# A routed expert layer: gathers five tiles ahead, scatters that wait only where a new expert opens, and a tile's expert read one tile earlier

## The chip, the cores and the metric

The kernel runs on one core of a Trainium2 chip. The metric is the device time of one execution in microseconds; three runs were timed. One further execution was recorded by the hardware profiler, and all trace times below are from it. Its span runs from the first to the last instruction.

## The reference, cut to what matters

The whole computation is two transformer layers over x of shape 4 x 512 x 512 (2,048 tokens of width 512). Only its last part is touched by the change: a mixture of 8 experts, two per token.

```python
probs = softmax(xf @ gate_weight.T + xf @ gate_delta.T)
routing_weights, selected = top_k(probs, 2)
routing_weights = routing_weights / routing_weights.sum(-1, keepdims=True)
gup = einsum('th,eho->teo', xf, gate_up_proj) + 2 * lora(xf)     # 8 experts, width 2 * 256
gates, h = split(gup, 2)
out = einsum('tei,eih->teh', silu(gates) * h, down_proj) + 2 * lora(h)
y = sum over the two selected experts of routing_weight * out
x = x + tanh(g_ffn[1]) * y
```

The kernel computes each token only for its two experts. The tokens of an expert are laid out in tiles of 128; an expert's last tile is filled up with tokens of weight zero. On these inputs the router of the reference sends 200, 950, 1141, 188, 361, 489, 452 and 315 tokens to the experts, which is 2, 8, 9, 2, 3, 4, 4 and 3 tiles, 35 in all. The program always walks `NT` = 39 tiles; the last four have weight zero throughout.

## The kernel before

The earlier stages (context, first feed-forward layer, attention) are not touched. `stage_route` normalises the tokens, writes them and their routing weights to the DRAM tensor `tokens` (520 floats a row), starts `out` with the residual, and makes the plan in SBUF: `K.ids` (which 128 token rows a tile takes), `K.owner` (which expert's weight column counts) and `K.tile_plan` (the expert number of each tile, then for each expert the count of tiles up to its end). The plan's last steps are a chain between VectorE and TensorE (`plan` of both engines, L1885 and L1994).

`stage_experts` then walks the 39 tiles, with a program written out for each engine:

- GpSimd (POOL): `gather(j)` is an indirect DMA of a tile's 128 rows of `tokens` into one of three buffers `xg`; `scatter(j)` is an indirect DMA that adds the tile's result `y` (three buffers) to the rows of `out`. Before the loop gathers 0 to 2 are issued, and in step j of the loop `gather(j + 3)` and then `scatter(j)`. A token has two experts, so two tiles of different experts can add to the same row: the scatter waits until the one before it has landed, always (L2102).
- TensorE (PE): in step j `turn_h(j)` (2 transposes), `turn_x(j + 2)` (4 transposes, waits for the gathered tile), `owner(j + 1)` (a register load of the tile's expert from `K.tile_plan`, a wait until that expert's weights are in, the slot number), `up(j + 1)` (12 matmuls), `down(j)` (6 matmuls).
- ScalarE (ACT) and VectorE (DVE) split the transposed tiles into two parts, make silu and the gated product, and ACT's `weigh(j)` (L2141) writes `y` with the routing weight; from tile 3 on it waits until the scatter that used the same buffer has landed.
- SyncE (SP): the expert weights stand in a ring of three slots of 3 MB. The load of expert e + 3 starts when the last tile of expert e is through `down`, and after the load before it (L2082 to L2086).

Gathers and scatters are issued from one queue (software), the weight loads from another (hardware); both use the core's 16 DMA engines.

Of the kernel before, what the change touches and what calls it, by code (L numbers as in the profile page):

```python
# [21 lines left out]
P = 128  # L22
# [1537 lines left out]
def stage_route(K, gate_t, lora_a, lora_b_t, expert_w, tokens, out):  # L1560
# [4 lines left out]
    with ExitStack() as ctx:  # L1565
# [43 lines left out]
        below16, ones16 = sb("r_below16", [P, P], BF16), sb("r_ones16", [P, P], BF16)  # L1609
        heads16, earlier16 = sb("r_heads16", [P, P], BF16), sb("r_earlier16", [P, P], BF16)  # L1610
        number16 = sb("r_number16", [P, 2], BF16)
        mask4 = sb("r_mask4", [P, 4])
        upto16 = sb("r_upto16", [P, 2, E], BF16)

# [131 lines left out]
        def _(dve):  # L1746
# [138 lines left out]
            def plan():  # L1885

                dve.wait_ge(chosen_made.sem, chosen_made.at(B - 1))
                for h in range(2):
                    ins = dve.tensor_copy(members16[:, h, :].rearrange("p (e c) -> p e c", e=4),
                                          before[:, TT, 4 * h:4 * h + 4].unsqueeze(2).to_broadcast([P, 4, 32]))  # L1890
                ins.then_inc(members_made.sem, 1)
                dve.wait_ge(counted.sem, counted.at(0))
                settle(dve.tensor_scalar(count_i[:, :], p_r[:, 128:130], float(P - 1), None, ALU.add))
                settle(dve.tensor_scalar(count_i[:, :], count_i[:, :], 7, None, ALU.logical_shift_right))
                dve.tensor_scalar(count16[:, :], count_i[:, :], 1.0, None, ALU.max).then_inc(count_made.sem, 1)
                settle(dve.tensor_scalar(count_f[:, :], count_i[:, :], 1.0, None, ALU.max))
                for h in range(2):
                    ins = dve.tensor_scalar(past[:, h:h + 1], mem[:, :], count_f[:, h:h + 1], 1024.0, ALU.is_ge,
                                            ALU.mult)
                settle(ins)  # L1900
                dve.wait_ge(firsts_made.sem, firsts_made.at(0))
                dve.tensor_copy(K.tile_plan[0:1, NT:NT + E], p_r[0:1, 140:140 + E])
                dve.tensor_scalar(limit[:, 0:1], p_r[:, 134:135], 4096.0, None, ALU.add)
                dve.tensor_tensor(limit[:, 1:2], p_r[:, 134:135], not_last[:, :], ALU.add)
                for h in range(2):
                    ins = dve.scalar_tensor_tensor(first_tile[:, h:h + 1], p_r[:, 132 + h:133 + h], mem[:, 0:1],
                                                   past[:, h:h + 1], ALU.add, ALU.add)
                settle(ins)
                for h in range(2):
                    dve.tensor_scalar(used[:, h, :], col[:, 0:NT], first_tile[:, h:h + 1], None, ALU.is_equal)  # L1910
                    dve.tensor_scalar(used16[:, h, :], col[:, 0:NT], first_tile[:, h:h + 1], None, ALU.is_equal)
                    ins = dve.tensor_scalar(picked[:, h, :], col[:, 0:NT], limit[:, h:h + 1], None, ALU.is_ge)
                settle(ins)
                for h in range(2):
                    for e in range(4):
                        dve.tensor_scalar(owner16[:, h, e, :], used[:, h, :], mask4[:, e:e + 1], None, ALU.mult)
                settle(dve.tensor_tensor(picked[:, :, :], picked[:, :, :], used[:, :, :], ALU.add))
                dve.tensor_scalar(picked16[:, :, :], picked[:, :, :], weight[:, 0:1], None,
                                  ALU.mult).then_inc(used_made.sem, 1)
                dve.wait_ge(owners_made.sem, owners_made.at(0))  # L1920
                dve.tensor_copy(K.ids[:, :], p_n[0][:, 0:NT])
                dve.tensor_copy(K.owner[:, :, :].rearrange("p e j -> p (e j)"), p_n[1][:, 0:E * NT])
                settle(dve.tensor_copy(K.tile_plan[0:1, 0:NT], p_n[2][0:1, 0:NT]))
# [22 lines left out]
        def _(pe):  # L1946
# [47 lines left out]
            def plan():  # L1994
# [18 lines left out]
                          start=True, stop=True)  # L2013
                for h in range(2):
                    pe.matmul(p_n[2][0:1, 0:NT], number16[:, h:h + 1], used16[:, h, :], start=h == 0, stop=h == 1)
                pe.wait_ge(plan_made.sem, plan_made.at(0))
                for h in range(2):
                    ins = pe.matmul(p_n[0][:, 0:NT], table16[:, h, :], picked16[:, h, :], start=h == 0, stop=h == 1)
# [23 lines left out]
def stage_experts(K, expert_w, tokens, out):  # L2042
# [3 lines left out]
    with ExitStack() as ctx:  # L2046
        sb, ps = K.scope(ctx)
        IT = I // P
        xg = sb("e_x", [P, 3, ROW])
        xt_hi, xt_lo = sb("e_xt_hi", [P, 2, KT, P], F32R), sb("e_xt_lo", [P, 2, KT, P], F32R)  # L2050
        silu = sb("e_silu", [P, I])
        h = sb("e_h", [P, 2, I])
# [6 lines left out]
        p_ht = ps("e_ht")  # L2059
        p_y = [ps(f"e_y{n}") for n in range(2)]  # L2060

        x_in = [Signal(K, f"e_x_in{n}", unit=16) for n in range(3)]
        x_turned = Signal(K, "e_x_turned")
        xt_hi_made = Signal(K, "e_xt_hi_made")
        xt_lo_made = Signal(K, "e_xt_lo_made")
# [7 lines left out]
        picked = Signal(K, "e_picked")  # L2073
        weighed = Signal(K, "e_weighed")
        y_out = Signal(K, "e_y_out")
        y_stored = Signal(K, "result_added", unit=16)
        block = ctx.enter_context(K.nc.Block())

        @block.sync
        def _(sp):  # L2080
            for e in range(SLOTS, E):
                last = sp.value_load(K.tile_plan[0:1, NT + e - SLOTS:NT + e - SLOTS + 1], min_val=1, max_val=NT)  # L2082
                sp.wait_ge(y_made.sem, last)
                sp.wait_ge(K.ring_in.sem, K.ring_in.at(e - 1))
                sp.dma_start(f32(K.ring[:, e % SLOTS, :, :, :]).rearrange("p h c n -> p (h c n)"),
                             expert_w[e].rearrange("p h c n -> p (h c n)")).then_inc(K.ring_in.sem, 16)  # L2086
            sp.wait_ge(y_stored.sem, y_stored.at(NT - 1))

        @block.gpsimd
        def _(pool):  # L2090
            def gather(j):
                if j >= 3:
                    pool.wait_ge(x_turned.sem, x_turned.at(j - 3))
                    pool.wait_ge(weighed.sem, weighed.at(j - 3))
                pool.indirect_dma_start(xg[:, j % 3, :], None, tokens,  # L2095
                                        bass.IndirectOffsetOnAxis(ap=K.ids[:, j:j + 1], axis=0)
                                        ).then_inc(x_in[j % 3].sem, 16)

            def scatter(j):
                pool.wait_ge(y_out.sem, y_out.at(j))  # L2100
                if j:
                    pool.wait_ge(y_stored.sem, y_stored.at(j - 1))  # L2102
                pool.indirect_dma_start(out, bass.IndirectOffsetOnAxis(ap=K.ids[:, j:j + 1], axis=0), y[:, j % 3, :],  # L2103
                                        None, compute_op=ALU.add).then_inc(y_stored.sem, 16)

            for j in range(3):
                gather(j)
            for j in range(NT):
                if j + 3 < NT:
                    gather(j + 3)  # L2110
                scatter(j)
            pool.wait_ge(y_stored.sem, y_stored.at(NT - 1))

        @block.scalar
        def _(act):
# [20 lines left out]
            def weigh(j):  # L2136
                act.wait_ge(y_made.sem, y_made.at(j))
                act.wait_ge(weighed.sem, weighed.at(j))
                if j >= 3:
                    act.wait_ge(y_stored.sem, y_stored.at(j - 3))  # L2140
                act.activation(y[:, j % 3, :], p_y[j % 2][:, :], ACT.Copy,  # L2141
                               scale=weight[:, j % 2:j % 2 + 1]).then_inc(y_out.sem, 1)

# [12 lines left out]
        def _(dve):  # L2156
# [16 lines left out]

            def pick(j):

                dve.wait_ge(x_in[j % 3].sem, x_in[j % 3].at(j // 3))
                dve.tensor_tensor(picks[:, j % 2, :], xg[:, j % 3, D:ROW], K.owner[:, :, j],
                                  ALU.mult).then_inc(picked.sem, 1)

            def weigh(j):  # L2180
# [22 lines left out]
        @block.tensor  # L2203
        def _(pe):
            def turn_x(j):
                pe.wait_ge(x_in[j % 3].sem, x_in[j % 3].at(j // 3))
                if j >= 2:
                    pe.wait_ge(xt_lo_made.sem, xt_lo_made.at(j - 2))
                for k in range(KT):
                    ins = pe.transpose(p_x[j % 2][:, k * P:(k + 1) * P], xg[:, j % 3, k * P:(k + 1) * P],  # L2210
                                       K.ident[:, :])
                ins.then_inc(x_turned.sem, 1)

# [28 lines left out]

            def owner(j):

                e = pe.value_load(K.tile_plan[0:1, j:j + 1], min_val=0, max_val=E - 1)
                pe.wait_ge(K.ring_in.sem, e * 16 + 16)
                return e % SLOTS

            turn_x(0)
            turn_x(1)  # L2250
            slot = owner(0)
            up(0, slot)
            for j in range(NT):
                turn_h(j)
                if j + 2 < NT:
                    turn_x(j + 2)
                if j + 1 < NT:
                    following = owner(j + 1)
                    up(j + 1, following)
                down(j, slot)  # L2260
                slot = following


def flamingo_kernel(nc, a, out):
# [4 lines left out]
    with ExitStack() as ctx:  # L2269
# [26 lines left out]
        K.ring_in = Signal(K, "e_weights_in", unit=16)  # L2296
        K.ids = sb("e_ids", [P, NT], U32)
        K.owner = sb("e_owner", [P, E, NT])
        K.tile_plan = sb("e_tile_plan", [1, NT + E], I32)
        stage_route(K, a["gate_t"], a["L1_ffn_gate_lora_A"], a["gate_b_t"], expert_w, tokens, out)  # L2300
        stage_experts(K, expert_w, tokens, out)

# [31 lines left out]
```

## Time and profile before

| | us |
|---|---|
| median of three timed runs | 1936.45 (1934.0 to 1938.38) |
| profiled execution, its time | 1929.96 |
| span of the profiled execution | 1928.1 |
| first gather is issued (the expert tiles begin) | 1620.07 |
| first scatter, last scatter are issued | 1638.94, 1916.73 |

So some 308 of 1928 us belong to the stage that the change touches; a row below that names an `e_` tile is of this stage. The time of the profiled execution lies 1.86 us above its span.

### The profile page before, as it was taken

The page shows a single profiled execution, that of the slowest core. Times are in us where ns is not written, and L with a number is a line of the kernel's source. Part 1 is how long each engine was busy: PE and PEld are TensorE (multiplying, and loading weights), DVE is VectorE, ACT ScalarE, POOL GpSimd, SP SyncE. Part 2 cuts the span into 40 slices and gives each one's busy share as a digit, 9 for nine tenths or more (in the row PEclk, how much of TensorE's full clock was granted, in tenths as well). Part 3 has the DMA queues.
Part 4 walks back from the last instruction along what each step waited for, and adds up shares of the span by engine and source line. Part 5 has one row for each costly group of instructions (what it writes and reads, how often), then busy time and mean ns, then how long its engine had stood idle before and what let it go on. Part 6 is the DMA issues. An engine that isn't in the chain of part 4 may idle for free. (4 is left out here: it accounts for less than half of the span.)

```text
span 1928.1 us, 27650 instructions
## 1 busy us (share of the span) xinstructions
PE 1612.1 (84%) x8502; PEld 1336.3 (69%) x8502; DVE 1198.8 (62%) x2600; ACT 816.8 (42%) x1719; POOL 503.7 (26%) x392
## 2 busy tenths in 40 slices
PE   5577648999896999999999999999999434777785
PEld 4456536676674888888888888888888323555564
DVE  7677738665643777777777777777777655222121
ACT  3344343454442655555555555555554221222122
POOL 3667711443420200211011200121000000333232
PEclk8798878999997999999999999999999756989898
DMA  3233140455541010011001010010000441555643
GB/s 131 109 131 152 54 169 24 157 184 180 175 148 55 1 45 22 22 44 44 22 9 34 22 44 22 22 44 22 12 9 12 175 181 39 137 138 133 196 74 59
DMA packets 76304, 156.69 MB, mean 81 GB/s; under 512 B 9984, under 2 KB 26752, under 8 KB 73936
## 3 DMA queue, kind: packets, MB, share of 16 engines
q1 hardware_dynamic: 67504, 135.28, 20.4%
q0 software_dynamic: 8736, 20.61, 5.6%
q8 instruction: 33, 0.54, 0.1%
q14 instruction: 31, 0.25, 0.0%
HBM read 95.25 MB, written 60.62 MB: 81 GB/s over the span
## 5 line engine op out<-in xcount | busy, mean ns | idle before, releaser
L1263 POOL TENSOR_TENSOR q_rs<-q_ms,power 128x4 f32<-128x4 f32 x64 | 75.2, 1175 | 711.2 <-DVE q_ms L1380 711.2
L1329 ACT ACTIVATE prob<-p_s,a_bias,q_rs 128x512 f32<-128x512 f32 x256 | 199.3, 778 | 36.4 <-DVE a_bias L1392 36.2
L1337 ACT ACTIVATE pt_hi<-p_t 128x512 fp32r<-128x512 f32 x256 | 152.8, 597 | 66.8 <-PE p_t L1498 66.8
L1385 DVE TENSOR_REDUCE neg_max<-p_s 128x1 f32<-128x512 f32 x256 | 174.5, 682 | 1.7 <-PE p_s L99 1.7
L1406 DVE TENSOR_TENSOR pt_lo<-p_t,pt_hi 128x512 fp32r<-128x512 f32 x256 | 174.6, 682 | 0.8 <-ACT pt_hi L1337 0.8
L1498 PE MATMUL p_t<-ident,prob 128*128 128x128 f32 x1024 | 153.6, 272 | 0.5 <-DVE prob L1401 0.5
L97 PE MATMUL p_o<-pt_hi,v_in 128*128 128x256 f32 x512 | 153.8, 300 | 0.1
L1375 DVE SCALAR_TENSOR_TENSOR q_lo<-p_q,qw,q_hi 128x512 fp32r<-128x512 f32 x64 | 48.0, 751 | 167.4 <-ACT q_sq L1323 167.4
L99 PE MATMUL p_o<-pt_hi,v_in 128*128 128x256 f32 x512 | 143.0, 279 | 0.0
L98 PE MATMUL p_o<-pt_lo,v_in 128*128 128x256 f32 x512 | 142.4, 278 | 0.0
L1498 PEld LDWEIGHTS p_t<-ident,prob 128*128 128x128 f32 x1024 | 122.8, 141 | 19.3 <-DVE prob L1401 1.8
L1401 DVE TENSOR_SCALAR prob<-prob,a_inv 128x512 f32<-128x512 f32 x256 | 128.2, 501 | 0.0
L1320 ACT ACTIVATE q_hi<-p_q,qw 128x512 fp32r<-128x512 f32 x64 | 44.0, 688 | 178.4 <-PE p_q L99 178.4
L1419 DVE SCALAR_TENSOR_TENSOR x<-p_q,gates,x 128x512 f32 (+1 forms) x128 | 96.1, 751 | 34.3 <-PE p_q L99 31.8
L97 PE MATMUL p_s<-k_in,q_hi 128*128 (+1 forms) x256 | 117.2, 458 | 0.0
L1087 PE MATMUL f_y<-w2q,h_hi 128*128 128x512 f32 x256 | 103.5, 404 | 11.6 <-DVE h_lo L950 11.6
L1066 PE MATMUL p_h<-xt_hi,w1q 128*128 128x512 f32 x256 | 102.9, 402 | 10.8 <-DVE w1q L906 10.8
L2103 POOL DMA_INDIRECT out<-e_y,e_ids x39 | 61.8, 1586 | 183.2 <-ACT e_y L2141 121.9
L950 DVE TENSOR_TENSOR h_lo<-f_act,h_hi 128x512 fp32r<-128x512 f32 x64 | 51.4, 805 | 92.4 <-ACT h_hi L1025 92.4
L97 PE MATMUL p_q<-wo_hi,o_hi 128*128 128x512 f32 x256 | 102.0, 398 | 3.6 <-DVE x L1419 3.5
L97 PE MATMUL p_q<-xt_hi,wq_hi 128*128 (+1 forms) x256 | 100.9, 394 | 3.1 <-DVE wq_lo L1368 3.1
L1067 PE MATMUL p_h<-xt_lo,w1q 128*128 128x512 f32 x256 | 102.4, 400 | 0.0
(329 smaller groups left out, 4388.8 us busy)
## 6 DMA issues: line engine op xcount, KB each, us to landing
e_ring<-experts_split SPq DMA_DIRECT2D x8, 3072.0 KB, 12.1
experts_split<-f_w_hi SPq DMA_DIRECT2D x48, 256.0 KB, 3.2
experts_split<-f_early SPq DMA_DIRECT2D x48, 256.0 KB, 3.3
keys_split<-k_out SPq DMA_DIRECT2D x4, 2048.0 KB, 6.4
values_split<-v_out SPq DMA_DIRECT2D x4, 2048.0 KB, 11.3
f_early<-in_L_ffn_gate_up_proj SPq DMA_DIRECT2D x32, 256.0 KB, 2.9
k_in<-keys_split SPq DMA_DIRECT2D x16, 512.0 KB, 4.9
v_in<-values_split SPq DMA_DIRECT2D x32, 256.0 KB, 2.8
```

What stands on the lines that cost most here:

```text
L97: pe.matmul(out, lhs_hi, rhs_hi, start=start, stop=False)
L98: pe.matmul(out, lhs_hi, rhs_lo, start=False, stop=False)
L99: return pe.matmul(out, lhs_lo, rhs_hi, start=False, stop=stop)
L1066: pe.matmul(p_h[f % 2][:, :], w, K.xt_hi[:, k, cols], start=k == 0, stop=False)
L1067: ins = pe.matmul(p_h[f % 2][:, :], w, K.xt_lo[:, k, cols], start=False, stop=k == KT - 1)
L1087: pe.matmul(p_y[t][:, :], h_hi[:, f % 2, rows], w2q[:, f, :], start=f == 0, stop=False)
L1329: act.activation(prob[:, u % 4, :], p_s[u % 4][:, :], ACT.Exp, bias=bias[:, u:u + 1], scale=q_rs[:, u // TT % 2, u % TT:u % TT + 1], accum ...
L1337: act.activation(pt_hi[:, u // 2 % 2, :, (u % 2) * P:(u % 2 + 1) * P], p_t[u % 2][:, :].rearrange("p (t n) -> p t n", t=TT), ACT.Copy).the ...
L1385: dve.tensor_reduce(neg_max[:, u:u + 1], p_s[u % 4][:, :], AX.X, ALU.max, negate=True).then_inc(max_made.sem, 1)
L1401: dve.tensor_scalar(prob[:, u % 4, :], prob[:, u % 4, :], inv[:, u:u + 1], None, ALU.mult).then_inc(p_made.sem, 1)
L1406: dve.tensor_tensor(pt_lo[:, u // 2 % 2, :, (u % 2) * P:(u % 2 + 1) * P], p_t[u % 2][:, :].rearrange("p (t n) -> p t n", t=TT), f32(pt_hi[ ...
L1498: ins = pe.transpose(p_t[u % 2][:, t * P:(t + 1) * P], prob[:, u % 4, t * P:(t + 1) * P], K.ident[:, :])
```

## The change

Four things change. There are five `xg` buffers with five semaphores, so step j issues `gather(j + 5)`. Scatters have one semaphore for each of the three `y` buffers, and `scatter(j)` waits for the two scatters before it only if a bit of the plan says that tile j is the first of its expert (or one of the unused tiles at the end); the scatter three back is always waited for. The bit is a third row of `K.tile_plan`, made in the route stage by one copy and one combined operation on VectorE and two small matmuls; POOL loads it into a register for each tile and waits on a number computed from it. PE loads the expert of tile j + 2 before `down(j)`, and only waits and computes the slot before `up`.

```diff
+                dve.tensor_copy(tiles[:, :], p_r[:, 134:135])
...
+                dve.scalar_tensor_tensor(K.tile_plan[0:1, NT + E:2 * NT + E], col[0:1, 0:NT], tiles[0:1, 0:1],
+                                         p_n[2][0:1, 64:64 + NT], ALU.is_ge, ALU.add)
...
+                for h in range(2):
+                    pe.matmul(p_n[2][0:1, 64:64 + NT], heads16[:, 0:1], used16[:, h, :], start=h == 0, stop=h == 1)
...
-        xg = sb("e_x", [P, 3, ROW])
+        AHEAD = 5
+        xg = sb("e_x", [P, AHEAD, ROW])
...
-        y_stored = Signal(K, "result_added", unit=16)
+        y_stored = [Signal(K, f"result_added{n}", unit=16) for n in range(3)]
+        def landed(eng, j):
+            eng.wait_ge(y_stored[j % 3].sem, y_stored[j % 3].at(j // 3))
...
+            def scatter(j):
+                opens = pool.value_load(K.tile_plan[0:1, NT + E + j:NT + E + j + 1], min_val=0, max_val=1)
                 if j >= 3:
+                    landed(pool, j - 3)
+                for n in range(max(j - 2, 0), j):
+                    if n < 3:
+                        landed(pool, n)
+                    else:
+                        pool.wait_ge(y_stored[n % 3].sem, opens * 16 + y_stored[n % 3].at(n // 3 - 1))
+                        pool.sem_inc(K.apart, 1)
                 pool.wait_ge(y_out.sem, y_out.at(j))
-                if j:
-                    pool.wait_ge(y_stored.sem, y_stored.at(j - 1))
...
-            for j in range(3):
+            for j in range(AHEAD):
                 gather(j)
             for j in range(NT):
-                if j + 3 < NT:
-                    gather(j + 3)
+                if j + AHEAD < NT:
+                    gather(j + AHEAD)
                 scatter(j)
...
             turn_x(1)
-            slot = owner(0)
+            slot = ready(owner(0))
             up(0, slot)
+            following = owner(1)
             for j in range(NT):
                 turn_h(j)
                 if j + 2 < NT:
                     turn_x(j + 2)
                 if j + 1 < NT:
-                    following = owner(j + 1)
-                    up(j + 1, following)
+                    next_slot = ready(following)
+                    up(j + 1, next_slot)
+                if j + 2 < NT:
+                    following = owner(j + 2)
                 down(j, slot)
-                slot = following
+                slot = next_slot
```

## Rows read from the trace of the kernel before

**Rows 1.** The page: chain that ended last, by engine and line, shares of the span.
```profile
DMA 10%; issue 3%; PE 2%; POOL 0%; ACT 0%; POOLq 0%; DVE 0%; ACTq 0%
```
**Rows 2.** The same chain in order of time: start us, duration us, what.
```profile
1638.94 4.66 DMA out<-e_y,e_ids
1643.65 0.54 issue
1644.40 11.98 DMA out<-e_y,e_ids
...
1670.37 4.54 DMA out<-e_y,e_ids
1674.95 2.35 issue
...
1768.58 11.43 DMA out<-e_y,e_ids
...
1911.69 4.29 DMA out<-e_y,e_ids
1916.02 0.71 issue
1916.73 1.55 POOL out L2103
```
**Rows 3.** Timeline of POOL; in brackets idle time before, and what ended it.
```profile
1638.94 1.64 POOL L2103 DMA_INDIRECT out<-e_y,e_ids  x1 [10.96 <-ACT e_y L2141]
1640.89 1.00 POOL L2095 DMA_INDIRECT e_x<-tokens,e_ids  x1 [0.30 <-issue]
...
1664.97 1.59 POOL L2103 DMA_INDIRECT out<-e_y,e_ids  x1 [4.95 <-ACT e_y L2141]
1666.86 0.99 POOL L2095 DMA_INDIRECT e_x<-tokens,e_ids  x1 [0.30 <-issue]
1670.37 1.59 POOL L2103 DMA_INDIRECT out<-e_y,e_ids  x1 [2.52 <-ACT e_y L2141]
```
**Rows 4.** Waits in the expert stage: who for whom, us, times, longest us.
```profile
PE e_x L2210 <- DMA e_x<-tokens,e_ids: 57.1, 24, 6.6
POOL out L2103 <- DMA out<-e_y,e_ids: 49.1, 6, 10.0
PE e_g L97 <- issue: 7.8, 23, 0.4
```
**Rows 5.** Timeline of all engines around tiles 0 and 1.
```profile
1636.99 0.42 DVE L2166 TENSOR_TENSOR e_h<-e_g,e_silu 128x256 f32<-128x256 f32 x1 [2.42 <-ACT e_silu L2127]
...
1637.97 0.69 ACT L2141 ACTIVATE e_y<-e_y,e_weight 128x512 f32<-128x512 f32 x1 [1.01 <-PE e_y L99]
1637.99 0.60 PE L2210 MATMUL e_x<-ident,e_x 128*128 128x128 f32 x4
...
1638.60 0.19 PEld L97 LDWEIGHTS e_g<-e_ring,e_xt_hi 128*128 128x128 f32 x1 [0.24 <-issue]
...
1642.12 0.42 DVE L2166 TENSOR_TENSOR e_h<-e_g,e_silu 128x256 f32<-128x256 f32 x1 [1.97 <-ACT e_silu L2127]
```
**Rows 6.** The gather's line (L2095): time from issue to landing.
```profile
DMA to landing us min/median/max: 3.4/4.2/10.8
```
**Rows 7.** Timeline of SP: weight loads; the first row merges all five.
```profile
1643.09 169.02 SPq L2085 DMA_DIRECT2D e_ring<-experts_split  x5
...
1767.29 0.33 SPq L2085 DMA_DIRECT2D e_ring<-experts_split  x1
...
1787.28 0.32 SPq L2085 DMA_DIRECT2D e_ring<-experts_split  x1
```
**Rows 8.** The page: weight loads, median us from issue to landing last.
```profile
e_ring<-experts_split SPq DMA_DIRECT2D x8, 3072.0 KB, 12.1
```
**Rows 9.** Groups of instructions by line: busy us, mean ns, then idle before.
```profile
L1906 DVE SCALAR_TENSOR_TENSOR r_first_tile<-r_r,r_mem,r_past 128x1 f32<-128x1 f32 x2 | 0.3, 196 | 0.0
...
L2015 PE MATMUL r_n<-r_used,r_number 128*1 128x39 bf16 x2 | 0.2, 194 | 0.0
```
**Rows 10.** Windows: stretch, busy us of PE, PEld, DVE, ACT, POOL; clock, DMA share, GB/s.
```profile
1643.00:1702.00 59.00, 44.49 (x195) 33.57 (x193) 13.50 (x40) 15.51 (x33) 20.58 (x16) 0.94 0.54 130
...
1868.00:1900.00 32.00, 26.66 (x120) 20.05 (x120) 8.46 (x25) 9.20 (x20) 12.87 (x10) 1.00 0.47 86
```

More of the change, by code:

```diff
@@ L1611, in stage_route @@
         number16 = sb("r_number16", [P, 2], BF16)
+        tiles = sb("r_tiles", [P, 1])
         mask4 = sb("r_mask4", [P, 4])
@@ L2060, in stage_experts @@
         p_y = [ps(f"e_y{n}") for n in range(2)]
-        x_in = [Signal(K, f"e_x_in{n}", unit=16) for n in range(3)]
+        x_in = [Signal(K, f"e_x_in{n}", unit=16) for n in range(AHEAD)]
         x_turned = Signal(K, "e_x_turned")
@@ L2086, in _ @@
                              expert_w[e].rearrange("p h c n -> p (h c n)")).then_inc(K.ring_in.sem, 16)
-            sp.wait_ge(y_stored.sem, y_stored.at(NT - 1))
+            for j in range(NT - 3, NT):
+                landed(sp, j)
         @block.gpsimd
@@ L2091, in gather @@
             def gather(j):
-                if j >= 3:
[L2093 to L2099, printed above, removed]
+                if j >= AHEAD:
+                    pool.wait_ge(x_turned.sem, x_turned.at(j - AHEAD))
+                    pool.wait_ge(weighed.sem, weighed.at(j - AHEAD))
+                pool.indirect_dma_start(xg[:, j % AHEAD, :], None, tokens,
+                                        bass.IndirectOffsetOnAxis(ap=K.ids[:, j:j + 1], axis=0)
+                                        ).then_inc(x_in[j % AHEAD].sem, 16)
+            def scatter(j):
+                opens = pool.value_load(K.tile_plan[0:1, NT + E + j:NT + E + j + 1], min_val=0, max_val=1)
+                if j >= 3:
+                    landed(pool, j - 3)
[5 more added lines that the diff above has]
+                        pool.sem_inc(K.apart, 1)
                 pool.wait_ge(y_out.sem, y_out.at(j))
-                if j:
-                    pool.wait_ge(y_stored.sem, y_stored.at(j - 1))
                 pool.indirect_dma_start(out, bass.IndirectOffsetOnAxis(ap=K.ids[:, j:j + 1], axis=0), y[:, j % 3, :],
-                                        None, compute_op=ALU.add).then_inc(y_stored.sem, 16)
-            for j in range(3):
+                                        None, compute_op=ALU.add).then_inc(y_stored[j % 3].sem, 16)
+            for j in range(AHEAD):
                 gather(j)
             for j in range(NT):
-                if j + 3 < NT:
-                    gather(j + 3)
+                if j + AHEAD < NT:
+                    gather(j + AHEAD)
                 scatter(j)
-            pool.wait_ge(y_stored.sem, y_stored.at(NT - 1))
+            for j in range(NT - 3, NT):
+                landed(pool, j)
         @block.scalar
@@ L2139, in weigh @@
                 if j >= 3:
-                    act.wait_ge(y_stored.sem, y_stored.at(j - 3))
+                    landed(act, j - 3)
                 act.activation(y[:, j % 3, :], p_y[j % 2][:, :], ACT.Copy,
@@ L2174, in pick @@
             def pick(j):
-                dve.wait_ge(x_in[j % 3].sem, x_in[j % 3].at(j // 3))
-                dve.tensor_tensor(picks[:, j % 2, :], xg[:, j % 3, D:ROW], K.owner[:, :, j],
+                dve.wait_ge(x_in[j % AHEAD].sem, x_in[j % AHEAD].at(j // AHEAD))
+                dve.tensor_tensor(picks[:, j % 2, :], xg[:, j % AHEAD, D:ROW], K.owner[:, :, j],
                                   ALU.mult).then_inc(picked.sem, 1)
@@ L2205, in turn_x @@
             def turn_x(j):
-                pe.wait_ge(x_in[j % 3].sem, x_in[j % 3].at(j // 3))
+                pe.wait_ge(x_in[j % AHEAD].sem, x_in[j % AHEAD].at(j // AHEAD))
                 if j >= 2:
@@ L2209, in turn_x @@
                 for k in range(KT):
-                    ins = pe.transpose(p_x[j % 2][:, k * P:(k + 1) * P], xg[:, j % 3, k * P:(k + 1) * P],
+                    ins = pe.transpose(p_x[j % 2][:, k * P:(k + 1) * P], xg[:, j % AHEAD, k * P:(k + 1) * P],
                                        K.ident[:, :])
@@ L2243, in owner, with ready @@
             def owner(j):
-                e = pe.value_load(K.tile_plan[0:1, j:j + 1], min_val=0, max_val=E - 1)
+                return pe.value_load(K.tile_plan[0:1, j:j + 1], min_val=0, max_val=E - 1)
+            def ready(e):
                 pe.wait_ge(K.ring_in.sem, e * 16 + 16)
@@ L2298, in flamingo_kernel @@
         K.owner = sb("e_owner", [P, E, NT])
-        K.tile_plan = sb("e_tile_plan", [1, NT + E], I32)
+        K.tile_plan = sb("e_tile_plan", [1, 2 * NT + E], I32)
         stage_route(K, a["gate_t"], a["L1_ffn_gate_lora_A"], a["gate_b_t"], expert_w, tokens, out)
```

## The prediction, as put on record

> **What bounds the kernel now.** I read first the page's chain that ended last, then the same chain in order of time. The chain lies in the expert stage alone: 9% of the span is scatters in flight, and PE, the engine that is busiest over the whole span, has 2% [rows 1]. In order of time it is one scatter behind the other: issued, 4.66 us until it has landed, 0.80 us more (to 1644.40) until the next one starts [rows 2]. POOL's timeline gives the same from the issuing side, scatter to scatter 5.40 us at the shortest (1664.97 to 1670.37) [rows 3]. From the first scatter at 1638.94 to the last at 1916.73 there are 38 steps in 277.8 us [rows 2], 7.31 us each, so 1.9 us a step comes on top of the bare scatter chain. Two things make it. The chain's "issue" pieces of 2.35 us between scatters [rows 2] are tiles that were late because of their gather: PE waited 57.1 us in 24 places for a gathered tile, up to 6.6 us [rows 4]. In program order a gather stands behind the scatter of four tiles earlier and starts 1.95 us after it [rows 3], and its tile is turned some 1.3 steps after that scatter. And where a weight load runs, a scatter takes 11.98 or 11.43 us in place of 4.66 [rows 2], which POOL waits out (six times, 49.1 us in all) [rows 4].
>
> The compute itself is faster than that. Where no gather is late, VectorE's gated product comes 5.13 us after the one of the tile before (1636.99 to 1642.12) [rows 5]. PE fills that time but for a gap of 0.24 us on its weight-load side, put down to "issue", ahead of the first `up` matmul, where the register load of the expert stands [rows 5].
>
> **The change, part by part.** I sum from the first scatter to the last, since what lies ahead and behind is nearly the same.
>
> Scatters of one expert: the wait for the scatter before goes. What then sets POOL is its own work: 1.95 us from a scatter's start to the gather's, 1.00 us for the gather, 0.30 us of issue [rows 3], 3.25 us a step, plus the new register load, two computed waits and two semaphore steps, x. The trace has no such load on POOL. From below x is 0, as the wait for y could cover it. From above I take 4.2 us, a gather's whole way from issue to landing [rows 6], certainly longer than reading one word. The nearest row is PE's own load from the same plan with its computed wait: between h at 1637.41 (1636.99 plus 0.42), for which PE waits ahead of its transposes, and the first `up` weights at 1638.60 there are 1.19 us [rows 5]. I take x = 1.2 and POOL 4.45 us a step, below 5.13.
>
> Gathers: now the gather behind scatter k is that of tile k+6. PE turns tile 2 at 1637.99, 0.95 us ahead of scatter 0 [rows 3, 5]; with 5.0 us a step tile k+6 is wanted 15 - 0.95 = 14.05 us after scatter k. It starts 1.95 us after it [rows 3] and lands 4.2 us later [rows 6]: 7.9 us to spare. So the 57.1 us go. The y buffers have about as much: ACT's third `weigh` on starts 15 - 0.97 us after scatter k [rows 3, 5], which lands after 4.66 us [rows 2]: 9.4 us to spare. The two extra gathers ahead of the loop stand behind gathers 0 to 2 and cost nothing as long as the first two land first.
>
> PE's load one tile earlier: its latency now comes behind 12 `up` matmuls of 2.9 us instead of behind transposes. The gap ahead of `up` was 0.34 us on average (7.8 us in 23 places) [rows 4] and 0.24 us in the step that I use [rows 5]. It can go wholly (4.89 us a step) or stay, for the slot is still computed there (5.13). I take the middle, 5.0 us.
>
> So 38 steps of 5.0 us are 190.0 us in place of 277.8: 87.8 us less. From this come off:
>
> - Weight loads. Five run among the tiles, from 1643.09 on [rows 7], behind tiles 1, 9, 18, 20 and 23 by the tile counts, and the tile after each opens an expert, so that its scatter still waits for one that a load slows to 11.98 us. It starts 11.98 + 0.80 = 12.8 us after it instead of 5.0, and POOL is 7.8 us late, less than the 7.9 us to spare: a load that stands alone is hidden. Those behind tiles 18 and 20 don't stand alone. They were 20 us apart [rows 7]; now the tiles are 10 us apart, and the second load waits for the first, 12.1 us [rows 8]. Scatter 19 goes out into the second load, and scatter 21 comes some 12.8 + 12.8 = 25.6 us after scatter 18 instead of 15: 10.6 us late, 2.7 us more than there is to spare. With something for a gather and a scatter that share a load I take 5 us for all five; the bounds are 0 and 5 x 7.8 = 39 us, if nothing is hidden.
> - The unused tiles 35 to 38 each wait for the scatter before: 4 x (5.40 - 5.0) = 1.6 us; bounds 0.2 (5.04 us a step without gathers, 1911.69 to 1916.73 [rows 2]) and 1.6.
> - The plan: a copy and a combined operation like one of 196 ns, two matmuls like those of 194 ns [rows 9], all on the chain ahead of the first gather: 4 x 0.2 = 0.8 us at most. I take 0.7.
>
> At one place a rule of the skill speaks on the weight loads. The slowed scatter took 11.98 us against 4.66 [rows 2]. The Trainium skill, page "DMA: Bandwidth & Descriptors", section "Queues, rings and completion order", says that each DMA engine takes turns between the queues that have work, packet by packet. By an estimate from that page a load could only double the 4.66 us to 9.3; POOL would be some 5 us late, the pair of loads would be hidden too, and the sum would be 5 us better. The trace does not agree (11.98, 11.43), and the sum goes by the trace.
>
> **Sum.** 87.8 - 5 - 1.6 - 0.7 = 80.5 us. The span of 1928.1 becomes 1847.6 and the profiled time of 1929.96 becomes 1849.5. The median of the timed runs, 1936.45, lies 6.5 us above that execution; against it the forecast is 1936.45 - 80.5 = 1856.
>
> PE's clock stays out of the sum. In the stretch 1643 to 1702, where PE sat idle for gathers, the granted clock was 0.94, in 1868 to 1900 it was 1.00, the full 2.4 GHz [rows 10]. The step of 5.13 us holds no wait; a gain from fewer clock drops is already in it.
>
> **Rivals.**
>
> - *The scatters stay one behind the other*: the bit is always 1, or a later scatter lands only after the earlier one in the queue. For it: no two scatters are ever in flight in this trace. Against it: gathers and scatters do overlap (a gather starts 1.95 us after a scatter that takes 4.66) [rows 2, 3]. A step would be 5.40 us, and as a chain of scatters never catches up, each load costs 11.98 - 4.66 = 7.3 us: 38 x 5.40 + 36.6 = 241.8 us, a gain of 277.8 - 241.8 - 0.7 = 35.3: 1901.
> - *POOL becomes the bound*: x is above 1.75 us, so that 3.25 + x exceeds 5.0. With x = 3 a step is 6.25 us: 237.5 + 5 + 0.7, a gain of 34.6, 1902. For it: POOL is already the busiest of the engines that serve PE (20.58 us against 15.51 and 13.50 in 59 us) [rows 10]. Against it: PE does the like in 1.19 us at most.
> - *Slower*: the same place, with x above 4.06 us, from which POOL's step exceeds the 7.31 us of before. At the upper bound of 4.2 it is 7.45 us: 283.1 + 5 + 0.7, 11.0 us more: 1947. Only a register load as slow as a whole gather would do that.
> - *Nothing gained*: x happens to lie within 0.3 us below that point.
>
> **Chances and range.** Compute-bound steps as forecast 0.78; scatters in series 0.07; POOL the bound but faster 0.10; slower 0.03; no change 0.02. The forecast's own range: at best 4.89 us a step, nothing lost but 0.3 us in the plan, 277.8 - 185.8 - 0.5 = 91.5, 1845; at worst 5.13 us, all 39 us of the loads, 1.6 and 0.8: 277.8 - 194.9 - 41.4 = 41.5, 1895. The range takes in that and the two rivals near 1902: 1842 to 1903. About 0.2%, 4 us, is what a measurement of this kernel can tell from no change; faster by more 0.95, within it 0.02, slower by more 0.03.
>
> **What the changed profile would show.** PE's wait for gathered tiles falls from 57.1 us to under 10. POOL's wait for a landed scatter is left only at tiles that open an expert and at the unused ones. Scatter starts inside an expert lie 4.9 to 5.1 us apart, shorter while POOL catches up. The chain that ended last runs through PE's `up` and `down` in place of scatters. The gap ahead of `up` is under 0.24 us. POOL's idle time ahead of a scatter ends with ACT's y or a register load, by which x is read. The prediction is wrong if POOL has no idle time left in steps without a weight load, if scatter spacing inside an expert stays at 5.4 us, or if the tiles behind a weight load wait for their gathers as before, several gathers then sharing one slow stretch.

## The result, and the profile after

The changed kernel takes 1851.99 us (median of four runs, 1850.51 to 1856.98) against 1936.47 us: a ratio of 0.957, 95% interval 0.9554 to 0.9586, so 84 us less between the medians. The forecast was 1856, in a range of 1842 to 1903. The profiled execution took 1853.23 us with a span of 1851.4.

The page's chain that ended last, shares of the span by engine:

```profile
DMA 6%; issue 3%; PE 1%; POOL 1%; POOLq 0%; ACT 0%; DVE 0%; ACTq 0%
```

In [rows 1] DMA had 10%. The chain still ends in scatters, for the reason below, but it is no longer made of them from end to end: POOL's own instructions stand between them.

Waits in the expert stage: who for whom, us in total, times, longest us:

```profile
POOL out L2121 <- DMA out<-e_y,e_ids: 66.8, 11, 10.6
...
PE e_x L2229 <- DMA e_x<-tokens,e_ids: 15.3, 5, 6.2
...
ACT e_y L2160 <- DMA out<-e_y,e_ids: 9.5, 2, 5.1
...
PEld e_g L97 <- issue: 0.5, 1, 0.5
```

Against [rows 4] PE's wait for gathered tiles fell from 57.1 to 15.3 us, and 6.6 us of that is the first two tiles, which nothing can be ahead of; three gathers are still late (0.69, 4.50 and 3.51 us). POOL waits longer for landed scatters than before (66.8 against 49.1 us), in 11 places: five tiles that open an expert, tile 3 (while a `y` buffer holds one of the first three tiles, the kernel waits for it whatever the bit says), the four unused tiles, and tile 34, whose own `y` was ready only 0.27 us before it started. ACT waits for a landed scatter only twice (9.5 us). POOL's total says how long it stood, not what it cost.

POOL's timeline, the first scatter and then those behind the first weight load: start, duration, in brackets idle time before and what ended it:

```profile
1640.48 1.64 POOL L2121 DMA_INDIRECT out<-e_y,e_ids  x1 [10.31 <-ACT e_y L2160]
...
1657.32 1.57 POOL L2121 DMA_INDIRECT out<-e_y,e_ids  x1 [8.58 <-DMA out<-e_y,e_ids]
...
1663.13 1.59 POOL L2121 DMA_INDIRECT out<-e_y,e_ids  x1 [2.95 <-DMA out<-e_y,e_ids]
1665.03 0.99 POOL L2106 DMA_INDIRECT e_x<-tokens,e_ids  x1 [0.30 <-issue]
1666.32 1.59 POOL L2121 DMA_INDIRECT out<-e_y,e_ids  x1 [0.30 <-issue]
1668.21 0.99 POOL L2106 DMA_INDIRECT e_x<-tokens,e_ids  x1 [0.31 <-DMA out<-e_y,e_ids]
1669.51 1.59 POOL L2121 DMA_INDIRECT out<-e_y,e_ids  x1 [0.30 <-ACT e_y L2160]
...
1718.86 1.59 POOL L2121 DMA_INDIRECT out<-e_y,e_ids  x1 [1.96 <-ACT e_y L2160]
...
1723.71 1.59 POOL L2121 DMA_INDIRECT out<-e_y,e_ids  x1 [1.97 <-ACT e_y L2160]
```

The scatter at 1657.32 (tile 2) opens an expert and waits for one that the weight load slowed; that of tile 3, at 1663.13, waits 2.95 us for the one of tile 2, although both are of one expert. Then POOL catches up, scatter to scatter 3.19 us (1663.13 to 1666.32). Between gather and scatter there are 0.30 us, as in [rows 3] between scatter and gather, where no register is loaded: the load and the computed waits show no time of their own. Where POOL has caught up, scatters are 4.85 us apart (1718.86 to 1723.71) and wait for ACT's y, that is for the compute.

VectorE's gated product, one row a tile; behind it what ACT and PE waited for in the one long step:

```profile
1741.12 0.42 DVE L2185 TENSOR_TENSOR e_h<-e_g,e_silu 128x256 f32<-128x256 f32 x1 [1.68 <-ACT e_silu L2146]
1745.96 0.42 DVE L2185 TENSOR_TENSOR e_h<-e_g,e_silu 128x256 f32<-128x256 f32 x1 [1.69 <-ACT e_silu L2146]
...
1751.07 0.69 ACT L2160 ACTIVATE e_y<-e_y,e_weight 128x512 f32<-128x512 f32 x1 [5.13 <-DMA out<-e_y,e_ids]
1751.63 0.42 PEld L2229 LDWEIGHTS e_x<-ident,e_x 128*128 128x128 f32 x4 [4.74 <-DMA e_x<-tokens,e_ids]
...
1757.09 0.42 DVE L2185 TENSOR_TENSOR e_h<-e_g,e_silu 128x256 f32<-128x256 f32 x1 [3.29 <-ACT e_silu L2146]
```

A step is 4.84 us (1741.12 to 1745.96), where [rows 5] had 5.13. Of the 38 steps three are longer than 4.9 us: 5.75 (tile 7 to 8), 11.13 (the one shown, 23 to 24) and 10.13 (26 to 27). In the shown one the scatter of tile 19 and the gather of tile 25 arrive together, at 1751, where the weight load behind tile 20 ends. It had to wait for the one behind tile 18 and was issued at 1739.32, where this row of SP's timeline, which merges it with the next load, begins:

```profile
1739.32 19.06 SPq L2095 DMA_DIRECT2D e_ring<-experts_split  x2
```

After the wait, 4.50 us in which PE was idle, PE runs slowly for a while, matmul to matmul 0.43 us in place of 0.23. The granted clock from 1752.4 to 1755.4 was 0.50, the lower of its two levels (1.2 GHz), and from 1756 on 1.00. This adds some 1.6 us: the product's wait for silu is 3.29 in place of 1.69. And the run of the last scatters is a chain again. Both from the chain in order of time:

```profile
1752.44 0.43 PE e_g L97
...
1757.34 0.23 PE e_y L97
...
1823.16 4.73 DMA out<-e_y,e_ids
1827.93 0.52 issue
1828.45 0.22 POOLq L2111
1828.67 4.68 DMA out<-e_y,e_ids
...
1839.68 1.55 POOL out L2121
```

### The profile page after: what moved, and what is told of

Read it like the earlier page. It is cut to its first block and busy times, and to the rows that moved or that the text cites. A ratio compares the mean times of both kernels' runs of the same rounds, so it can differ in the third digit from the quotient of the medians.

```text
span 1851.4 us, 27855 instructions
## 1 busy us (share of the span) xinstructions
PE 1581.4 (85%) x8504; PEld 1324.0 (72%) x8504; DVE 1198.0 (65%) x2602; ACT 813.6 (44%) x1719; POOL 501.9 (27%) x392
## 3 DMA queue, kind: packets, MB, share of 16 engines
q0 software_dynamic: 8736, 20.61, 6.0%
## 5 line engine op out<-in xcount | busy, mean ns | idle before, releaser
L1087 PE MATMUL f_y<-w2q,h_hi 128*128 128x512 f32 x256 | 103.3, 404 | 11.7 <-DVE h_lo L950 11.5
L1344 ACT ACTIVATE o_hi<-p_o 128x512 fp32r<-128x512 f32 x64 | 38.3, 599 | 149.5 <-PE p_o L99 149.5
## 6 DMA issues: line engine op xcount, KB each, us to landing
e_ring<-experts_split SPq DMA_DIRECT2D x8, 3072.0 KB, 11.7
```

The lines of the kernel that those rows point to most:

```text
L1087: pe.matmul(p_y[t][:, :], h_hi[:, f % 2, rows], w2q[:, f, :], start=f == 0, stop=False)
```

## The experiments

Times are medians; each ratio is against the kernel before on the same chip.

**Each part by itself.** Five gather buffers alone, in the kernel before:

```diff
-        xg = sb("e_x", [P, 3, ROW])
+        xg = sb("e_x", [P, 5, ROW])          # with five semaphores
...
-                if j + 3 < NT:
-                    gather(j + 3)
+                if j + 5 < NT:
+                    gather(j + 5)
```

> The kernel before with five gather buffers alone; every scatter still waits for the one before, and PE loads the expert as before. Theory: the gather wait goes and the scatter chain is left as the bound, 38 steps of 5.4 us plus 5 x 7.3 us for the weight loads, 242 us in place of 278: about 1901. Rival (gathers were the whole of it, scatters then hide behind the compute): 38 x 5.1 plus some 12 us, about 1870.

1901.2 us, ratio 0.9839 (0.9798 to 0.988). First to last scatter it takes 245.2 us against the 242 of the theory, and the waits show what is left (its own trace):

```profile
POOL out L2104 <- DMA out<-e_y,e_ids: 117.1, 34, 9.1
```

34 of 39 scatters now wait for the one before. The rival falls.

The overlapping scatters alone, in the changed kernel:

```diff
-        AHEAD = 5
+        AHEAD = 3
...
-                    next_slot = ready(following)
-                    up(j + 1, next_slot)
-                if j + 2 < NT:
-                    following = owner(j + 2)
+                    following = owner(j + 1)     # load and wait together, as before
+                    up(j + 1, following)
```

> The changed kernel with three gather buffers and PE's load as before, so of the change only the overlapping scatters. Theory: a gather still starts behind the scatter of four tiles earlier, so two tiles take a step of 5.13 and one of 7.44 us as before; only the steps behind weight loads can be shorter: 1920 to 1937. Rival (the scatter chain, which holds most of the chain that ended last, is the bound by itself): about 1880 or less.

1935.68 us, ratio 1.0008 (0.9985 to 1.0032): nothing. Its waits are those of [rows 4] over again:

```profile
PEld e_x L2229 <- DMA e_x<-tokens,e_ids: 70.0, 24, 6.8
PE e_x L2229 <- DMA e_x<-tokens,e_ids: 64.2, 24, 6.6
...
POOL out L2121 <- DMA out<-e_y,e_ids: 47.0, 6, 9.4
```

So the waits between scatters, which filled the chain that ended last in [rows 1, 2], could be taken away without a gain: the late gathers held the pace.

PE's load alone, in the kernel before:

```diff
...
                 if j + 1 < NT:
-                    following = owner(j + 1)
-                    up(j + 1, following)
+                    next_slot = ready(following)
+                    up(j + 1, next_slot)
+                if j + 2 < NT:
+                    following = owner(j + 2)
                 down(j, slot)
```

> The kernel before with PE's load of the expert one tile earlier alone. Theory: the gap ahead of the 12 matmuls goes, 0.28 us a step, but the steps are bounded by gathers and scatters, so that at most every second one gains: 1931 (0 to 6 us less). Rival: the full 0.28 x 38 = 11 us, 1926.

1925.52 us, ratio 0.9949 (0.9928 to 0.997), 10 us less with an interval of 6 to 14. My theory, at most half of the gap, stands only at the very edge of it; the rival fits. Why each step gains though gathers bound it was not shown.

The changed kernel without the early load (the second half of the diff of the overlap experiment alone):

> The changed kernel with PE's load of the expert as before. Theory: a step of 5.13 in place of 4.84 us, 38 x 0.29 = 11 us more, less some 3 us because the weight loads find more time to hide in: 1860. Rival (the load is hidden behind PE's queue either way): 1852.

1862.68 us, ratio 0.9632 (0.9595 to 0.9669), 11 us more than the changed kernel. Steps are 5.11 us, with long ones of 11.11 and 9.29 as before. The load was on the path.

**The scatter chain put back.** The changed kernel with every scatter waiting:

```diff
-                opens = pool.value_load(K.tile_plan[0:1, NT + E + j:NT + E + j + 1], min_val=0, max_val=1)
...
-                    if n < 3:
-                        landed(pool, n)
-                    else:
-                        pool.wait_ge(y_stored[n % 3].sem, opens * 16 + y_stored[n % 3].at(n // 3 - 1))
-                        pool.sem_inc(K.apart, 1)
+                    landed(pool, n)
```

> The changed kernel in which every scatter waits for the two before it (no bit, no register load on POOL). Theory: the scatter chain is the bound again, 38 x 5.45 plus 5 x 7.3 us = 244 in place of the 199 us measured from the first to the last scatter: about 1896. Rival (POOL's register load and computed waits cost as much as the overlap gives): 1852 or less.

1900.64 us, ratio 0.9812 (0.9791 to 0.9832). First to last scatter it takes 250.3 us; the spacing is mostly 5.5 to 5.9 us, a little above the 5.45 used. With the gathers ahead the overlap is worth some 48 us; with the gathers late it was worth none.

**What the long steps are.** The weight loads cut to a twelfth:

```diff
-                sp.dma_start(f32(K.ring[:, e % SLOTS, :, :, :]).rearrange("p h c n -> p (h c n)"),
-                             expert_w[e].rearrange("p h c n -> p (h c n)")).then_inc(K.ring_in.sem, 16)
+                sp.dma_start(f32(K.ring[:, e % SLOTS, 0, 0, :]), expert_w[e, :, 0, 0, :]).then_inc(K.ring_in.sem, 16)
```

> The changed kernel with the five weight loads among the tiles cut to a twelfth (0.26 MB in place of 3 MB); the experts 3 to 7 are computed with partly old weights. Theory: the steps of 11.13, 10.13 and 5.75 us and the clock drop behind them come from the weight loads: 12 to 13 us less, 1839. Rival (they come from POOL's own pace or from two transfers in one queue): 1850 or more.

1837.89 us, ratio 0.9503 (0.9477 to 0.9529). After the first, short step all are 4.83 to 4.86 us, but for a shorter last one. So the weight loads cost some 14 us, about what the three long steps hold over 4.84 (12.5 us).

More to spare instead: eight gather buffers, five result buffers.

```diff
-        AHEAD = 5
+        AHEAD = 8
+        YS = 5                               # in place of 3, wherever y and its semaphores are counted
```

> The changed kernel with eight gather buffers and five result buffers, so that POOL may be some 14 us later before PE waits. Theory: the two long steps behind the loads of tiles 18, 20 and 23 go, the scatter chain at the end stays: 11 us less, 1841. Rival (gathers and scatters that queue up behind one load are late whatever the number of buffers, or the extra waits cost POOL more than they give): 1849 or more.

1839.46 us, ratio 0.9504 (0.9483 to 0.9525), faster than both kernels: its interval lies wholly below the change's 0.9554 to 0.9586. The steps over the same stretch:

```profile
1742.54 0.43 DVE L2186 TENSOR_TENSOR e_h<-e_g,e_silu 128x256 f32<-128x256 f32 x1 [1.70 <-ACT e_silu L2147]
1747.39 0.43 DVE L2186 TENSOR_TENSOR e_h<-e_g,e_silu 128x256 f32<-128x256 f32 x1 [1.70 <-ACT e_silu L2147]
1752.23 0.43 DVE L2186 TENSOR_TENSOR e_h<-e_g,e_silu 128x256 f32<-128x256 f32 x1 [1.70 <-ACT e_silu L2147]
```

They stay 4.85 us throughout, but for a shorter first and last one. Full weight loads run, and all that they delayed is hidden. Which buffers did it? Eight and three, then five and five:

```diff
-        YS = 5
+        YS = 3                               # first kernel; the second: AHEAD = 5, YS = 5
```

> The changed kernel with eight gather buffers and its three result buffers. Theory (behind the loads of tiles 18, 20 and 23 a gather and a scatter end at the same time, the load's end, so that either buffer alone holds PE): at most 3 us less, 1849 to 1852. Rival (the gathers alone had run out of time to spare): 1841.

> The changed kernel with its five gather buffers and five result buffers. Theory (as for eight gather buffers alone): at most 3 us less, 1849 to 1852. Rival (the result buffers alone had run out): 1841.

1847.19 us, ratio 0.9539 (0.9498 to 0.958), and 1856.83 us, ratio 0.9578 (0.9539 to 0.9618). Both intervals overlap the change's, so it is the traces that tell them apart. With more gather buffers alone the long steps shrink to 7.04, 6.68 and 5.77 us. PE then waits for the first two tiles only, and ACT twice for a result buffer (first kernel):

```profile
ACT e_y L2161 <- DMA out<-e_y,e_ids: 8.7, 2, 5.0
...
PE e_x L2230 <- DMA e_x<-tokens,e_ids: 6.6, 2, 6.3
```

With more result buffers alone the long steps are 12.23 and 7.83, and several of 6 us appear. ACT no longer waits for a landed scatter, but PE waits for more gathers (second kernel):

```profile
PE e_x L2230 <- DMA e_x<-tokens,e_ids: 21.0, 10, 6.3
```

Two of the ten places are the first tiles, as in every kernel; eight are late gathers, up from three in the changed kernel. The first kernel lies between theory and rival, the second beyond the theory. So the gathers had the least to spare, the result buffers come second, and neither alone hides all of the loads. That five and five is no better than five and three may lie in the edit itself: with five result buffers the kernel waits for the first five tiles whatever the bit says, so two more scatters, of tiles 4 and 5, wait for the one before (second kernel, POOL's timeline):

```profile
1667.65 1.59 POOL L2122 DMA_INDIRECT out<-e_y,e_ids  x1 [2.83 <-DMA out<-e_y,e_ids]
...
1673.35 1.59 POOL L2122 DMA_INDIRECT out<-e_y,e_ids  x1 [2.81 <-DMA out<-e_y,e_ids]
```

Up to the third weight load PE waits for five late gathers here, in the changed kernel for one. What five result buffers give without these two waits was not run.

**Why a scatter beside a weight load is so slow.** The load in six pieces, one after the other has landed:

```diff
...
+                for c in range(NC):
+                    piece = sp.dma_start(f32(K.ring[:, e % SLOTS, :, c, :]), expert_w[e, :, :, c, :])
+                    if c + 1 < NC:
+                        piece.then_inc(piece_in.sem, 16)
+                        sp.wait_ge(piece_in.sem, piece_in.at((e - SLOTS) * (NC - 1) + c))
+                    else:
+                        piece.then_inc(K.ring_in.sem, 16)
```

> The changed kernel with each weight load among the tiles in six pieces of 0.5 MB, each issued when the one before has landed. Theory (a scatter is starved while a hardware-queue transfer runs and gets through in the gaps): scatters beside a load land after 5 to 7 us in place of 11 to 13, a load takes some 20 us, the long steps of 11.13 and 10.13 us shrink: about 1845. Rival (the two queues share the engines evenly and only the bytes count): a scatter takes as long as before, and as the load takes longer the stalls grow: 1855 or more.

1876.1 us, ratio 0.9694 (0.967 to 0.9718). By the time the rival is nearer, by the mechanism the theory. Scatters landed after 7.2 us at the worst, against 14.1 in the changed kernel, as its line says below; but a piece of 0.5 MB took 5.3 us, so a load some 32 us and not 20, and PE now waited for weights. This kernel's DMA issues (KB each, median us to landing):

```profile
e_ring<-experts_split SPq DMA_DIRECT2D x30, 512.0 KB, 5.3
```

Its scatter line:

```profile
DMA to landing us min/median/max: 4.6/5.0/7.2
```

And PE's wait for the weights, us in total, times, longest us:

```profile
PE e_g L97 <- DMA e_ring<-experts_split: 30.0, 3, 12.0
```

The pieces differ from the whole load in two ways: they have gaps, and their packets are small. The changed kernel's scatter line:

```profile
DMA to landing us min/median/max: 4.7/5.0/14.1
```

Its DMA queues in the expert stage: packets, MB, share of 16 engines:

```profile
q0 software_dynamic: 8736, 20.61, 47.7%
q1 hardware_dynamic: 720, 15.73, 17.6%
```

On average a packet of the weight load is 15.73 MB / 720 = 21.8 KB, one of a gather or scatter 20.61 MB / 8736 = 2.4 KB. The last kernel issues the pieces without waits between them (for all eight experts, so that the count that PE waits on stays simple):

```diff
...
+                for c in range(NC):
+                    sp.dma_start(f32(K.ring[:, e % SLOTS, :, c, :]), expert_w[e, :, :, c, :]).then_inc(K.ring_in.sem, 16)
```

> The changed kernel with every expert's weight load issued as six transfers of 0.5 MB back to back, without waits between them, so that its packets are 2 KB in place of the 21.8 KB that 15.73 MB in 720 packets come to; a gather or scatter has 2.4 KB (20.61 MB in 8736 packets). Theory (each DMA engine takes turns between the two queues packet by packet, so that large packets starve the other queue): a scatter beside a load lands after at most 9 us in place of 11 to 14, a load takes 13 to 20 us, the steps of 11.13 and 10.13 us fall below 8: 1841 to 1847. Rival (a load starves the other queue whatever its packets are): scatters land after 11 us and more, 1852 or above.

1843.07 us, ratio 0.9509 (0.947 to 0.9548). Its hardware queue in the expert stage, and its pieces:

```profile
q1 hardware_dynamic: 8160, 15.73, 19.1%
...
e_ring<-experts_split SPq DMA_DIRECT2D x30, 512.0 KB, 9.1
```

Its scatter line:

```profile
DMA to landing us min/median/max: 4.5/4.9/9.7
```

The same bytes in 8160 packets: a scatter lands after at most 9.7 us (0.7 above what the theory asked for) against 14.1, and the long steps are down to one of 8.85 and one of 5.5 us. The rival falls. No pause shows between the pieces: behind tile 18 the DMA engines were busy for at least 0.68 of every microsecond from 1728 to 1741. But these are still six transfers in place of one; a whole load as one transfer of small packets, or six transfers of large ones, was not run, so the size of a packet and the number of transfers are not told apart.

## Why the prediction was right, step by step

- *The mechanism* held: compute-bound steps, POOL catching up after the tiles that open an expert, a chain of scatters only at the end. First to last scatter 199.2 us (1640.48 to 1839.68) against 190 + 5 + 1.6 = 196.6 forecast and 277.8 before.
- *The step*, "I take the middle, 5.0 us": it is 4.84 us. PE's gap went wholly, and the run without the early load shows 5.11. That is 0.05 us less than the forecast's best, 4.89: the load cost a little more than the gap of 0.24 us by which it was priced. 38 x 0.16 = 6 us better than forecast.
- *POOL's x*, "I take x = 1.2": the trace shows 3.19 us for a whole step of POOL against the 3.25 summed without x, so x was much too high. The forecast hung on it more than it says. With 4.45 us a step POOL would make up only 0.55 us a tile, 4.4 us in the eight tiles from one weight load to the next, of the 7.8 us by which a load makes it late, so the loads that stand alone would not all have been hidden. They mostly were because a real step of POOL makes up 1.65 us a tile (4.84 - 3.19). That part was luck.
- *The weight loads*, "I take 5 us for all five": 12.5 us in the long steps (5.75, 11.13 and 10.13 less 4.84 each), some 14 us by the run with small loads. This term was the one most off. The place was right for the pair behind tiles 18 and 20, but the size was 2.7 us and measured 6.3. The load behind tile 23, which the forecast had hidden, cost 5.3, and the one behind tile 1 cost 0.9. Left out were the clock after a long wait (1.6 us in the shown step) and that a faster PE leaves less time to spare: with 4.84 us a step it is 14.52 - 0.95 - 6.15 = 7.4 us in place of 7.9.
- *The end*, 1.6 us: tiles 34 to 38 take 22.1 us (1817.56 to 1839.68), 2.8 more than four steps of 4.84. A scatter behind a scatter costs 5.5 us here even without gathers, not the 5.04 that gave the lower bound.
- *The plan*, 0.7 us: from the last of the four operations of L1877 (now L1878) in the route stage to the first gather it took 10.67 us and takes 10.97, so 0.3 us. That operation itself starts 1.9 us later in the profile after, behind work that the change does not touch.
- *The sum* came out better than its terms. From first to last scatter the 6 us won by the step are outweighed by 7.5 us more for the loads and 1.2 us more at the end. The profiled execution was forecast at 1849.5 and took 1853.23, 3.7 us more; the median was forecast at 1856 and is 1851.99, 4 us less. The sign differs because the profiled execution of before lay 6.5 us below its median and that of after 1.2 us above. That the two numbers are so close is in part luck.
- *Two readings* were slips without effect. The row at 1637.99 is tile 3's, not tile 2's (which is at 1632.61), so the three steps counted from it are right. And before the change a tile was wanted some 0.8 step, not 1.3, after the scatter that its gather stood behind (1664.97 to 1669.30, where a wait of 1.76 us begins).
- *The signs*: scatter starts inside an expert (4.85 us apart), the gap ahead of `up` and POOL's idle time came about as named. Two did not. PE's wait for gathered tiles is 15.3 us, not under 10, and the chain that ended last does not run through `up` and `down` (DMA 6%, PE 1%). One sign of being wrong came true in part: behind tiles 20 and 23 PE waits for its gathers, 4.50 and 3.51 us.
- *The rule weighed in the prediction*: the Trainium skill, page "DMA: Bandwidth & Descriptors", section "Queues, rings and completion order", has the engines take turns packet by packet. I took a turn for equal bytes, got 9.3 us, and found that the trace did not agree. With the packet sizes of the trace the rule fits both kernels: a packet of the load is 21.8 KB, nine times that of a gather or scatter, and with packets of 2 KB the worst scatter took 9.7 us. So the step that failed is likely the equal turns of my estimate and not the rule; that a packet as the profile counts it is one such turn, no run shows.
- *The rivals*: scatters in series and POOL as the bound did not happen. The price of the first, 1901, was met by the kernels that have it (1901.2 and 1900.64).

The parts alone give 35, 0 and 10 us, 45 together; all at once they give 84. The rest is what a part can give only once another no longer holds the pace: with the gathers ahead, the overlap gives 38 us (1901.2 to 1862.68) and the early load then 11, while with the gathers ahead and the scatters in a chain the early load gave nothing clear (1901.2 without it, 1900.64 with it).

## What to carry to other kernels

A chain that ended last can be full of one kind of transfer that is worth nothing by itself: where two loops of nearly equal length hold the pace (here gather to gather and scatter to scatter), removing one gives nothing (the scatters') or less than half (the gathers'), and the rest comes only with both. Buffers are counted by the longest stretch in which the queue stands still, not by the usual latency: here five ahead were nearly enough for a weight load that came alone, and eight, with five result buffers, hid three that came close together (six and seven were not run). Where a large load and small transfers share the DMA engines, look at the size of a packet in each queue before giving the load its shape.

## What the runs showed of the hardware that I had not expected

- A load whose packets are 21.8 KB on average holds transfers with 2.4 KB packets back until about its end (the worst scatter 14.1 us); as six transfers of 2 KB packets the same bytes let them through in at most 9.7 us.
- A register load and two waits on computed numbers on POOL, between two indirect transfers, took no visible time (0.30 us from gather to scatter, as from scatter to gather before, where no register is loaded).
- A 0.5 MB load of 2 KB packets, with gathers and scatters beside it, took 5.3 us (median), so six, each started when the one before has landed, take some 32 us, nearly three times as long as one of 3 MB (11.7 us).
